# The first four adjacency tiles loaded through ScalarE's DMA queue at the start

## The chip, the cores and the metric

The kernel runs on all 8 cores of one Trainium2 chip, each on its own 1,024 rows of the result; the cores do not talk to each other. The time is device microseconds of the slowest core. The median of three timed runs before the change is 143.77 us (143.3 to 143.93).

## The reference

One graph attention layer over 8,192 nodes with 128 features. `adj` is an 8,192 x 8,192 int32 matrix of zeros and ones with ones on the diagonal.

```python
Wh = h @ W_w.T
si = Wh @ a1
sj = Wh @ a2
e = si[:, None] + sj[None, :]
e = jnp.where(e >= 0, e, NEG_SLOPE * e)          # NEG_SLOPE = 0.2
e_masked = jnp.where(adj == 0, FILL_VAL, e)      # -1e9
alpha = jax.nn.softmax(e_masked, axis=1)
agg = alpha @ Wh
elu = jnp.where(agg > 0, agg, jnp.expm1(agg))
return _layer_norm(h + elu, gamma, beta)
```

## The kernel before

**Tiling.** Core c owns 1,024 rows, turned so that its own rows come first. The sum over neighbours runs over 64 tiles t of 128 nodes. Tile t of the adjacency matrix (transposed, 128 nodes by 1,024 own rows, int32, 512 KB) sits in one of 20 buffers of `adj_sb`; x is loaded in 16 groups of four tiles (`x0` to `x15`, 258 KB each) and stays in SBUF. For each tile VectorE makes the weights `wgt` (L633: the larger of a row of exponentials and a column factor, masked by a bitwise minimum with the adjacency bits), into one of 12 slots; TensorE then multiplies each of eight 128-column blocks of `wgt` with the tile's scaled x (L308, `product`) and adds into PSUM (`acc`). ScalarE scales the x tiles (L485). The projection by W comes only at the end, in the epilogue.

**Loads.** Before the change every load goes out on SyncE's queue, in the order that `loads_of` (L45) writes down: `aw` (the vectors a1, a2 and W, L271), x0, x1, x2, the tail (W transposed, gamma, beta, L262), a0, a1, x3, a2, a3, x4, a4, a5, a6, x5 and so on. Each load has its own semaphore. A tile from a20 on waits in SyncE until VectorE has used the tile that had its buffer (L251); the first 20 go out at once, as fast as the queue takes them. The last 12 tiles are loaded in two column spans (`b`, `c`).

**The opening.** TensorE does empty warm-up products (L296), then multiplies W by a1 and a2 once `aw` is there (L393). ScalarE copies the second of these out of PSUM (L517, its first instruction with data; its function table is loaded ahead of it). VectorE then works through x0, x1 and x2: own scores of x0 (L568), scores of x0, x1 and x2 (L581), the maximum over the first 12 tiles (L589), own scores of x1. TensorE spreads scores and the maximum over partitions by transposes (L303, L314), with warm-up products between. From these come the exponentials (L444, L451), the weights of tile 0, and the first `product`. The waits on x are by group: `dve.wait_ge(x_loaded[n], 16)`.

**Stages.** The running maximum is taken four times, ahead of tiles 0, 12, 24 and 40; at each of the later three ScalarE rescales `acc` (L479). The transposes of the column maxima for these stand ahead of tiles 7, 19 and 35 (`MAX_AT`, L42).

**The end.** The last twelve tiles' products are ordered by block, so that the epilogue of the first blocks (L373 transposes, L385 projections, exponential, layer norm, stores) runs beside the products of the later blocks.

Of the kernel before, what the change touches and what calls it, by code (L numbers as in the profile page):

```python
# [14 lines left out]
P = 128  # L15
# [11 lines left out]
BANKS = OWN // 2  # L27

BUFS = 20
SLOTS = 12  # L30
ENDS = 12
BY_BLOCK = 4
# [12 lines left out]
def loads_of():  # L45

    order = [f"x{n}" for n in range(FIRST_GROUPS)] + ["tail", "a0"]
    for t in range(1, NT - ENDS):
        if t - 1 in X_AT:
            order.append(f"x{X_AT[t - 1]}")  # L50
        order.append(f"a{t}")
    for c in range(len(SPANS)):
        order += [f"{'bc'[c]}{t}" for t in range(NT - ENDS, NT)]
    return order


def pieces_of():

    pieces, first = {}, 0
    for load in loads_of():  # L60
        if load[0] not in "abc":
            continue
        t = int(load[1:])
        c0, c1 = (0, OWN) if load[0] == "a" else SPANS["bc".index(load[0])]
        pieces[load] = (first, t, c0 * P, c1 * P)
        first += P * (c1 - c0) * P
    return pieces
# [5 lines left out]
def stage_of(t):  # L73

    return next(s for s, (t0, t1) in enumerate(STAGES) if t < t1)
# [7 lines left out]
def gat_kernel(nc, x_flat, adj_flat, a_and_w, w_t_and_rows, out):  # L83

    ctx = ExitStack()
    with ctx:
        def sb(name, shape, dt=F32):
            return ctx.enter_context(nc.sbuf_tensor(name, shape, dt))
# [4 lines left out]
        def sem(name):  # L93
            return ctx.enter_context(nc.semaphore(name))

        adj_sb = sb("adj_sb", [P, BUFS, ROWS], I32)
        x_sb = sb("x_sb", [P, NT, DB])
        own_scaled = sb("own_scaled", [P, OWN, DB])
        wgt = sb("wgt", [P, SLOTS, ROWS])
        junk = sb("junk", [P, 4, XB, D])  # L100
# [50 lines left out]
        rows_ready = sem("rows_ready")  # L151
        adj_loaded = [sem(f"adj_loaded{k}") for k in range(BUFS)]
        early_loaded = [sem(f'early_loaded{k}') for k in range(ENDS)]
# [45 lines left out]
        out_ready = sem("out_ready")  # L199
        out_stored = sem("out_stored")  # L200

        def flat(t):
            return t.rearrange("p b o -> p (b o)")

        def acc_of(b):

            k = part_of(b)
            n = b - PARTS[k][0]
            return acc[:, k, n * DB:(n + 1) * DB]
# [6 lines left out]
        def table_of(t):  # L216

            return own_scaled[:, t, :] if t < OWN else x_sb[:, t, :]

        def span(c):  # L220

            return slice(SPANS[c][0] * P, SPANS[c][1] * P)

        def end_sem(t, c):

            return (early_loaded, late_loaded)[c][t - (NT - ENDS)]
# [7 lines left out]
        @block.sync  # L234
        def _(sp):
            def load_x(n):
                first, count = GROUPS[n]
                rows = x_flat[first * P * DB:(first + count) * P * DB].rearrange("(p c) -> p c", p=P)
                sp.dma_start(x_sb[:, first:first + count, :].rearrange("p b k -> p (b k)"), rows).then_inc(  # L239
                    x_loaded[n], 16)  # L240

            pieces = pieces_of()

            def piece(load):
                first, t, c0, c1 = pieces[load]
                return adj_flat[first:first + P * (c1 - c0)].rearrange("(p c) -> p c", p=P)

            def load_adj(t):
                if t >= BUFS:

                    sp.wait_ge(e_ready, t - BUFS + 1)  # L251
                sp.dma_start(adj_sb[:, t % BUFS, :], piece(f"a{t}")).then_inc(adj_loaded[t % BUFS], 16)  # L252

            def load_end(t, c):

                if c == 0:

                    sp.wait_ge(e_ready, t - BUFS + 1)
                sp.dma_start(adj_sb[:, t % BUFS, span(c)], piece(f"{'bc'[c]}{t}")).then_inc(end_sem(t, c), 16)

            def load_tail():
                sp.dma_start(wgb_sb[:, :], w_t_and_rows).then_inc(tail_loaded, 16)  # L262

            def store(k):
                b0, b1 = PARTS[k]

                sp.wait_ge(out_ready, b1)
                rows = out[b0 * P:b1 * P, :].rearrange("(b p) k -> p b k", p=P)
                sp.dma_start(rows, work[:, b0:b1, :]).then_inc(out_stored, 16)

            sp.dma_start(aw_sb[:, :], a_and_w).then_inc(w_loaded, 16)  # L271
            for load in loads_of():
                if load == "tail":
                    load_tail()
                elif load[0] == "x":
                    load_x(int(load[1:]))
                elif load[0] in "bc":
                    load_end(int(load[1:]), "bc".index(load[0]))
                else:
                    load_adj(int(load[1:]))  # L280
            for k in range(len(PARTS)):
                store(k)

            sp.wait_ge(out_stored, 16 * len(PARTS))

        @block.tensor
        def _(pe):
# [19 lines left out]
            def product(t, b):  # L307
                return nc.tensor.matmul(acc_of(b), wgt[:, t % SLOTS, b * P:(b + 1) * P], table_of(t), start=False,  # L308
                                        stop=t == NT - 1, skip_group_check=True)
# [125 lines left out]
        def _(act):  # L435
# [74 lines left out]
            def positive(k):  # L510
                b0, b1 = PARTS[k]
                for b in range(b0, b1):
                    nc.scalar.activation(agg[:, b, :], blocks_of(k, proj_ps[k])[:, b - b0, :], ACT.Relu,  # L513
                                         scale=rden[:, b:b + 1]).then_inc(pos_ready, 1)

            act.wait_ge(v_done, 1)
            nc.scalar.copy(v2_row, v2_ps).then_inc(v_ready, 1)  # L517
            act.wait_ge(si_scored, 1)
# [43 lines left out]
        def _(dve):  # L562
# [68 lines left out]
            def weights(t, part):  # L631
                s = stage_of(t)
                return nc.vector.scalar_tensor_tensor(out=wgt[:, t % SLOTS, part], in0=(p_two, p_one)[s % 2][:, part],  # L633
                                                      scalar=g_cols[:, t:t + 1],
# [3 lines left out]
            def tile(t):  # L638
                if t >= SLOTS:

                    dve.wait_ge(used, t - SLOTS + 1)
                s = stage_of(t)
                if t == STAGES[s][0] > 0:
                    dve.wait_ge(g_ready, s + 1)
                    dve.wait_ge(p_ready, 2 * (s + 1))
                dve.wait_ge(adj_loaded[t % BUFS], 16 * (t // BUFS + 1))
                weights(t, slice(0, ROWS)).then_inc(e_ready, 1)

            def end_tile(t, c):

                dve.wait_ge(used, t - SLOTS + 1)
                dve.wait_ge(end_sem(t, c), 16)
                weights(t, span(c)).then_inc(end_ready, 1)

            def invert(k):
                b0, b1 = PARTS[k]

                dve.wait_ge(sums_taken, k + 1)
                nc.vector.tensor_scalar(den[:, b0:b1], flat(sums[:, b0:b1, D:DB]), TINY, None,
                                        ALU.max).then_inc(den_ready, 1)  # L660
                dve.wait_ge(den_ready, k + 1)
                nc.vector.reciprocal(rden[:, b0:b1], den[:, b0:b1]).then_inc(rden_ready, 1)
# [30 lines left out]
            def variance(k):  # L693
                b0, b1 = PARTS[k]
                dve.wait_ge(mean_ready, b1)
                nc.vector.tensor_scalar(var_eps[:, b0:b1], flat(mean_var[:, b0:b1, 1:2]), EPS, None,  # L696
                                        ALU.add).then_inc(var_ready, 1)
# [117 lines left out]
def build_program(nc):  # L815

    def given(name, shape, dt=F32):
        return nc.dram_tensor(name, shape, dt, kind="ExternalInput").ap()

    x_flat = given("x_flat", [NT * P * DB])  # L820
    adj_flat = given("adj_flat", [NT * P * ROWS], I32)
    a_and_w = given("a_and_w", [D, 2 + D])
    w_t_and_rows = given("w_t_and_rows", [D, D + 2])
    out = nc.dram_tensor("out", [ROWS, D], F32, kind="ExternalOutput").ap()
    gat_kernel(nc, x_flat, adj_flat, a_and_w, w_t_and_rows, out)
# [32 lines left out]
```

## Time and profile before

| | |
|---|---|
| median of the timed runs | 143.77 us (143.3 to 143.93) |
| profiled execution, whole | 144.54 us |
| spans of its 8 cores | 140.3 to 141.8 us |
| busy on the page's core (span 141.7 us): TensorE, VectorE, ScalarE | 130.4, 116.8, 42.8 us |
| moved by DMA | 38.62 MB, mean 273 GB/s |

The profile is of one execution, recorded on every core. A span runs from a core's first to its last instruction; the whole time has a few microseconds around it. The timeline lists instructions with their start and length and, in brackets, how long the engine sat idle before one and what released it. PE is TensorE's matmul, PEld its weight load, DVE VectorE, ACT ScalarE, SPq SyncE's instructions, DMA issues among them. A float32 product counts as two matmul records, so a tile has 16. "To landing" is the time from an issue to the completion of its transfer. The granted clock is a share of full speed. Start times of all rows are in us from the span's start.

### The profile page before, as it was taken

To read this page: it belongs to the slowest core of one execution; us is meant where nothing else is said; L and a number is where in the kernel's file an instruction comes from. 1 tells how busy PE (TensorE), PEld (TensorE's weight loads), DVE (VectorE), ACT (ScalarE), POOL (GpSimd) and SP (SyncE) were. 2 spreads that over 40 slices of the span, in tenths; PEclk is the share of its full clock that TensorE was granted. 3 is DMA by queue.
4 is the path that set the end of the run, shared out by engine and by line. 5 is a ranking of instruction groups with operands and counts; after the bars stand their busy time and mean duration, and the time that the engine had idled before them with its cause. 6 is when DMAs were issued, how large, how long until landed. Compare 5 with 4: busy or idle time off the path is not lost.

```text
span 141.7 us, 2935 instructions; the slowest of 8 cores (140.3 to 141.8 us)
## 1 busy us (share of the span) xinstructions
PE 130.4 (92%) x1091; PEld 123.9 (87%) x1091; DVE 116.8 (82%) x304; ACT 42.8 (30%) x141; POOL 4.6 (3%) x13
## 2 busy tenths in 40 slices
PE   4978999999989899999999899999999999999930
PEld 2746899999989899999998899999999999999910
DVE  0599989899789699878888998778788797968983
ACT  3119500038800026870000026992000000164430
POOL 3001000000000000000000000000000000002121
PEclk9999999999999999999999999999999999999998
DMA  4899999999999999999999999999999999300111
GB/s 105 178 320 307 346 329 329 334 348 313 309 365 305 311 282 313 344 350 323 316 346 329 330 340 291 319 315 302 346 344 276 338 345 295 114 0 0 56 37 56
DMA packets 14637, 38.62 MB, mean 273 GB/s; under 512 B 1568, under 2 KB 4384, under 8 KB 14624
## 3 DMA queue, kind: packets, MB, share of 16 engines
q1 hardware_dynamic: 14624, 38.45, 85.1%
q8 instruction: 8, 0.13, 0.3%
q14 instruction: 5, 0.04, 0.1%
HBM read 37.91 MB, written 0.52 MB: 271 GB/s over the span
## 4 chain that ended last, share of the span: by engine, by line
DMA 39%; PE 38%; SPq 14%; DVE 5%; issue 1%; ACT 1%; DVEq 0%
DMA adj_sb<-adj_flat 39%; PE acc L308 36%; SPq L252 8%; SPq L239 5%; DVE wgt L633 2%; DVE work L702 1%; DVE stats L685 1%; DVE agg L677 1%; DVE work L712 0%; PE p_two L385 0%; ACT work L507 0%; ACT agg L513 0%; PE p_one L385 0%; PE acc L385 0%; SPq L262 0%
## 5 line engine op out<-in xcount | busy, mean ns | idle before, releaser
L308 PE MATMUL acc<-x_sb,wgt 128*128 128x129 f32 x896 | 103.7, 276 | 1.9 <-DVE wgt L633 1.8
L308 PEld LDWEIGHTS acc<-x_sb,wgt 128*128 128x128 f32 x896 | 101.4, 192 | 3.7 <-DVE wgt L633 3.2
L633 DVE SCALAR_TENSOR_TENSOR wgt<-p_one,g_cols,adj_sb 128x1024 f32<-128x1024 f32 (+2 forms) x48 | 47.1, 1014 | 8.4 <-DMA adj_sb<-adj_flat 7.3
L633 DVE SCALAR_TENSOR_TENSOR wgt<-p_two,g_cols,adj_sb 128x1024 f32<-128x1024 f32 (+1 forms) x29 | 35.9, 1245 | 5.1 <-DMA adj_sb<-adj_flat 4.7
L485 ACT ACTIVATE x_sb<-x_sb,q_cols 128x128 f32<-128x128 f32 x56 | 17.2, 420 | 0.1
L308 PEld LDWEIGHTS acc<-own_scaled,wgt 128*128 128x128 f32 x128 | 14.7, 192 | 1.5 <-POOL own_scaled L809 0.9
L308 PE MATMUL acc<-own_scaled,wgt 128*128 128x129 f32 x128 | 15.4, 279 | 0.6 <-ACT x_sb L465 0.5
L581 DVE CUSTOM_DVE_ANT_0 junk<-x_sb,work 128x128 f32<-128x128 f32 x64 | 14.6, 287 | 0.9 <-DMA x_sb<-x_flat 0.8
L451 ACT ACTIVATE g_cols<-gap 128x12 f32<-128x12 f32 (+2 forms) x4 | 0.8, 212 | 43.5 <-DVE gap L602 43.5
L492 ACT COPY sums<-acc 128x258 f32<-128x258 f32 (+2 forms) x4 | 1.5, 375 | 29.4 <-PE acc L308 29.4
L296 PE MATMUL acc<-zeros 128*128 128x387 bf16 x21 | 6.2, 437 | 1.9 <-POOL zeros L805 1.9
L479 ACT ACTIVATE acc<-acc,shrink 128x129 f32<-128x129 f32 x24 | 6.5, 359 | 2.6 <-PE acc L308 2.6
L797 POOL TENSOR_TENSOR rstd<-var_eps,minus_half 128x2 f32<-128x2 f32 (+2 forms) x4 | 2.9, 733 | 123.8 <-DVE var_eps L696 123.8
L296 PEld LDWEIGHTS acc<-zeros 128*128 128x128 bf16 x21 | 2.6, 129 | 3.6 <-POOL zeros L805 1.9
L581 DVE DVE_READ_ACCUMULATOR2_ANT s_cols<- 128x1 f32 x64 | 5.3, 83 | 0.0
L568 DVE CUSTOM_DVE_ANT_0 junk<-x_sb,p_two 128x128 f32<-128x128 f32 x4 | 0.9, 285 | 5.3 <-PE p_two L393 5.3
L444 ACT ACTIVATE p_two<-agg 128x512 f32<-128x512 f32 x4 | 2.4, 600 | 4.8 <-DVE agg L616 4.8
L444 ACT ACTIVATE p_one<-agg 128x512 f32<-128x512 f32 x4 | 2.4, 602 | 4.4 <-DVE agg L616 4.4
L616 DVE TENSOR_SCALAR agg<-si_sb,top 128x512 f32<-128x512 f32 x7 | 3.4, 479 | 0.0
L668 DVE SCALAR_TENSOR_TENSOR work<-work,x_sb 128x256 f32<-128x256 f32 (+2 forms) x4 | 1.7, 424 | 1.2 <-ACT work L507 1.2
L702 DVE SCALAR_TENSOR_TENSOR work<-agg,mean_var,wide_sb 128x128 f32<-128x128 f32 x8 | 2.4, 342 | 0.0
L712 DVE SCALAR_TENSOR_TENSOR work<-work,rstd,wide_sb 128x128 f32<-128x128 f32 x8 | 2.4, 348 | 0.0
(68 smaller groups left out, 46.0 us busy)
## 6 DMA issues: line engine op xcount, KB each, us to landing
adj_sb<-adj_flat SPq DMA_DIRECT2D x52, 512.0 KB, 17.5
x_sb<-x_flat SPq DMA_DIRECT2D x16, 258.0 KB, 16.8
adj_sb<-adj_flat SPq DMA_DIRECT2D x12, 320.0 KB, 15.5
adj_sb<-adj_flat SPq DMA_DIRECT2D x12, 192.0 KB, 11.1
out<-work SPq DMA_DIRECT2D x2, 128.0 KB, 1.9
out<-work SPq DMA_DIRECT2D x1, 192.0 KB, 2.1
aw_sb<-a_and_w SPq DMA_DIRECT2D x1, 65.0 KB, 1.9
wgb_sb<-w_t_and_rows SPq DMA_DIRECT2D x1, 65.0 KB, 5.8
```

Of the source, the lines that this page charges most:

```text
L239: sp.dma_start(x_sb[:, first:first + count, :].rearrange("p b k -> p (b k)"), rows).then_inc(x_loaded[n], 16)
L252: sp.dma_start(adj_sb[:, t % BUFS, :], piece(f"a{t}")).then_inc(adj_loaded[t % BUFS], 16)
L296: nc.tensor.matmul(acc[:, n % BANKS, 0:3 * DB], zeros[:, 0:P], zeros[:, :], start=True, stop=True, skip_group_check=True)
L308: return nc.tensor.matmul(acc_of(b), wgt[:, t % SLOTS, b * P:(b + 1) * P], table_of(t), start=False, stop=t == NT - 1, skip_group_check=True)
L444: nc.scalar.activation((p_two, p_one)[s % 2][:, halves(h)], rise[:, halves(h)], ACT.Exp, scale=SLOPE - 1.0).then_inc(p_ready, 1)
L479: nc.scalar.activation(acc_of(b), acc_of(b), ACT.Copy, scale=shrink[:, s, b:b + 1]).then_inc(rescaled, 1)
L485: nc.scalar.activation(table_of(t)[:, 0:D], x_sb[:, t, 0:D], ACT.Copy, scale=q_cols[:, t:t + 1]).then_inc(scaled, 1)
L581: ins = nc.vector.tensor_tensor_reduce(junk[:, n % 2, k, :], x_sb[:, t, 0:D], v2_row, 1.0, 0.0, ALU.mult, ALU.add, s_cols[:, t:t + 1])
L616: nc.vector.tensor_scalar(rise[:, halves(h)], si, top_of(s), 0.0, ALU.add, ALU.max).then_inc(rise_ready, 1)
L633: return nc.vector.scalar_tensor_tensor(out=wgt[:, t % SLOTS, part], in0=(p_two, p_one)[s % 2][:, part], scalar=g_cols[:, t:t + 1], in1=ad ...
L702: nc.vector.scalar_tensor_tensor(out=work[:, b, :], in0=agg[:, b, :], scalar=mean_var[:, b, 0:1], in1=gamma_sb[:, :], op0=ALU.subtract, op ...
L797: nc.gpsimd.tensor_tensor(rstd[:, b0:b1], var_eps[:, b0:b1], minus_half[:, b0:b1], ALU.pow).then_inc(rstd_ready, 1)
```

## The change

ScalarE issues a0 to a3 as its first four instructions, with no wait, into buffers 0 to 3 and on the same semaphores; SyncE's `load_adj` returns at once for these four. The order of all other loads on SyncE's queue stays. `pieces` and `piece` move out of SyncE's block so that both engines can use them.

```diff
+FIRST_LOADS = 4
...
+        pieces = pieces_of()
+
+        def piece(load):
+            first, t, c0, c1 = pieces[load]
+            return adj_flat[first:first + P * (c1 - c0)].rearrange("(p c) -> p c", p=P)
...
             def load_adj(t):
+                if t < FIRST_LOADS:
+                    return
                 if t >= BUFS:
...
+            for t in range(FIRST_LOADS):
+                act.dma_start(adj_sb[:, t, :], piece(f"a{t}")).then_inc(adj_loaded[t], 16)
             act.wait_ge(v_done, 1)
             nc.scalar.copy(v2_row, v2_ps).then_inc(v_ready, 1)
```

## Rows read from the trace of the kernel before

**Rows 1.** Spans and clock of the cores: core 6.

```profile
core 6: 141.8 us, clock 0.993
```

**Rows 2.** Waits of core 6: engine and line, what for, us, times, longest.

```profile
DVE wgt L633 <- DMA adj_sb<-adj_flat: 12.3, 28, 1.0
...
PEld acc L308 <- DVE wgt L633: 3.0, 6, 0.9
```

**Rows 3.** Chain that ended last, core 6: start us, us, what.

```profile
62.37 16.34 DMA adj_sb<-adj_flat
...
80.15 43.37 PE acc L308 x384
...
133.19 0.52 PE p_one L385 x4
```

**Rows 4.** Timeline of core 6: start us, us, engine, line, operation, idle before.

```profile
5.27 0.27 ACT L517 COPY work<-p_two 128x128 f32<-128x128 f32 x1 [3.26 <-PE p_two L393]
...
5.38 0.29 DVE L568 CUSTOM_DVE_ANT_0 junk<-x_sb,p_two 128x128 f32<-128x128 f32 x1 [5.38 <-PE p_two L393]
...
7.02 1.15 PE L296 MATMUL acc<-zeros 128*128 128x387 bf16 x6
...
8.48 0.29 DVE L581 CUSTOM_DVE_ANT_0 junk<-x_sb,work 128x128 f32<-128x128 f32 x1 [0.48 <-DMA x_sb<-x_flat]
...
9.67 0.32 PE L314 MATMUL p_two<-ident,top 128*128 128x128 f32 x1 [1.51 <-DVE top L589]
...
12.95 13.28 PE L308 MATMUL acc<-own_scaled,wgt 128*128 128x129 f32 x111 [0.53 <-ACT x_sb L465]
...
15.10 1.86 PEld L308 LDWEIGHTS acc<-own_scaled,wgt 128*128 128x128 f32 x16 [0.29 <-DVE wgt L633]
...
17.14 9.01 PEld L308 LDWEIGHTS acc<-own_scaled,wgt 128*128 128x128 f32 x80 [0.18 <-DVE wgt L633]
```

**Rows 5.** Timeline of core 6, 0 to 9 us: table load and SyncE's issues.

```profile
0.72 1.28 ACT L517 ACT_TABLE_LOAD   x1 [0.72 <-PEq L833]
...
0.73 0.38 SPq L271 DMA_DIRECT2D aw_sb<-a_and_w  x1
...
1.16 1.36 SPq L239 DMA_DIRECT2D x_sb<-x_flat  x3
...
3.99 0.89 SPq L239 DMA_DIRECT2D x_sb<-x_flat  x1
```

**Rows 6.** The third x group's load on core 6: issue, and time to landing.

```profile
L239 SPq DMA_DIRECT2D x_sb<-x_flat x1: 432/432/432, 2.1 to 2.1; - x1
...
DMA to landing us min/median/max: 6.4/6.4/6.4
```

**Rows 7.** Stretches of core 6: busy time by engine, granted clock, DMA share, GB/s.

```profile
0.00:2.00 2.00, 0.07 (x1) 0.07 (x2) 0.00 (x0) 1.28 (x1) 1.10 (x8) 1.00 0.09 24
2.00:7.00 5.00, 5.00 (x19) 3.03 (x20) 1.62 (x15) 0.54 (x3) 0.00 (x0) 1.00 0.91 187
7.00:12.00 5.00, 3.25 (x22) 1.91 (x21) 4.45 (x31) 1.32 (x4) 0.00 (x0) 1.00 0.95 307
12.00:80.00 68.00, 65.89 (x566) 63.71 (x564) 60.57 (x161) 21.10 (x73) 0.61 (x1) 1.00 1.00 327
```

**Rows 8.** The page's DMA parts: queue with packets, then loads with KB and landing.

```profile
q1 hardware_dynamic: 14624, 38.45, 85.1%
...
adj_sb<-adj_flat SPq DMA_DIRECT2D x52, 512.0 KB, 17.5
...
x_sb<-x_flat SPq DMA_DIRECT2D x16, 258.0 KB, 16.8
...
aw_sb<-a_and_w SPq DMA_DIRECT2D x1, 65.0 KB, 1.9
```

**Rows 9.** Stretches of core 5 at its end, columns as in rows 7.

```profile
136.50:137.00 0.50, 0.11 (x1) 0.00 (x0) 0.50 (x3) 0.35 (x2) 0.40 (x1) 1.00 0.00 0
...
139.00:140.00 1.00, 0.00 (x0) 0.00 (x0) 0.53 (x2) 0.00 (x0) 0.14 (x1) 0.53 0.00 0
```

More of the change, by code:

```diff
@@ L240, in load_x @@
                     x_loaded[n], 16)
[L242 to L246, printed above, removed]
             def load_adj(t):
+                if t < FIRST_LOADS:
+                    return
                 if t >= BUFS:
```

## The prediction

> **What bounds the kernel now.** I read the cores first, then the busy shares by slice, then the waits, the chain of waits, and last the opening 20 us as a timeline beside the bytes moved in it. Core 6 is one of the slowest at 141.8 us [rows 1]; I work everything on it because its opening is the latest, and the slowest core is the time. In the slices the reader is to see TensorE near full through the whole streaming part, so that only small gaps can be won. The waits say what its small gaps are: VectorE waited 12.3 us in 28 pieces for adjacency tiles, and TensorE's weight loads waited 3.0 us for VectorE's product of them [rows 2]. The chain ends in one unbroken TensorE run from 80.15 us, which began when an adjacency tile had landed at 78.7 (62.37 + 16.34) and VectorE had used it; the third L385 projection closes it at 133.71, and a fixed epilogue follows [rows 3]. So there are two paths to the end: the DMA stream up to the tile behind 80.15 (tile 35, the one after the last column maximum), and TensorE's own work from its first product on. The second has slack. The run of 384 products takes 43.37 us, 0.113 us each [rows 3]. Ahead of 80.15 stand 35 tiles of 16 product passes, 560 x 0.113 = 63.2 us, three transposes at that pace, 0.3, and the two short starts behind VectorE, 0.29 + 0.18 [rows 4]. From the first product at 12.95 that would end at 76.95. It ends at 80.15: **TensorE's start may slip 3.2 us, to 16.15, before it costs anything.**
>
> What sets that start is x, not adjacency. On core 6 VectorE takes up the third x group at 8.48, after waiting 0.48 us for it, and TensorE's first product follows 4.47 us later [rows 4]; that group had been issued at 2.1 and landed 6.4 us on [rows 6]. So break-even for this group is 16.15 - 4.47 = 11.7 us.
>
> **The change part by part.** SyncE loses four issues. Its queue then sends groups x3 on sooner, worth nothing, since the DMA engines already move 327 GB/s at share 1.00 from 12 to 80 us [rows 7] and a request sent earlier only waits longer.
>
> ScalarE gains four issues ahead of its table load. At SyncE's pace (three in 1.36 us, 0.45 each) that is 1.8 us, then the 1.28 us load: free at 3.8 instead of 2.0 [rows 5]. Its first copy starts at 5.27, so 1.5 us of idle hides it [rows 4]. If each were held as long as SyncE's 0.89 us one [rows 5], ScalarE would be free at 5.6; below, x0 lands later than that, so even that end is zero.
>
> Order of the bytes. Every tile from a4 on has the same bytes ahead of it as before, so the stream's landings stay, less whatever the opening gains. x0 to x2 now have 2.1 MB of adjacency beside them that used to come behind. This is the price. In bytes (1 KB taken as 1024): aw 0.067, each x group 0.264, each tile 0.524 MB [rows 8]; aw and three groups make 0.859 MB. Moved so far in core 6: 0.05 MB by 2 us, 0.98 by 7, 2.52 by 12, then 327 GB/s [rows 7]. On that curve 0.859 MB is reached at 6.3 us, and the group landed at 8.5, so a landing is 2.2 us behind its byte count.
> No row shows two data queues side by side: all data went through one [rows 8]. Bounds for x2: its own bytes only, 8.5; behind all four tiles, 2.956 MB, 13.3 + 2.2 = 15.5. Between these I take the order of issue, the nearest row: SyncE issues every 0.45 us from 0.73 [rows 5]; with ScalarE doing the same from about 0.7, x2 goes out fourth on its queue and three whole tiles are requested by then: 2.432 MB, at 11.7, landing 13.9. Two credits: the first tile is issued at about 0.73 where the first x group is at 1.16, so the flow starts 0.4 us sooner [rows 5]; and the engines were only 0.91 and 0.95 busy in 2 to 7 and 7 to 12 us, 0.7 us idle in all, of which a second queue may fill half, 0.3 [rows 7]. x2 lands at 13.2.
>
> aw also goes beside a0. Its landing, 1.9 us after issue at 0.73 [rows 5, 8], can slip by at most one tile at the opening's 187 GB/s, 2.8 us, to 5.4, and the two small products behind it take to about 6.8. x0 behind one tile (0.855 MB, 6.3 + 2.2 - 0.7) lands at 7.8, so x0 covers it.
>
> A rule bears on this place. The Trainium skill, "DMA: Bandwidth & Descriptors", section "Issuing engines are not separate DMA queues", says that transfers started by ScalarE and SyncE run interleaved on the same 16 engines, so that a second issuer saves issue time alone; that speaks against this change, whose issue time was not what bound the opening. The same page's "Queues, rings and completion order" has an engine take turns between its queues packet by packet. No run here shows either yet; what turns would do is the first rival.
>
> The sum. x2 13.2, first product 13.2 + 4.47 = 17.7, which is 4.7 later; 3.2 of that is slack; **+1.5 us**, in the span and in the profiled execution alike (141.8 and 144.54; 2.7 lies around the span). That execution is 0.8 over the median of the timed runs, so I set the difference on the median: 143.77 + 1.5 = 145.3. Both ends: x2 at 15.5 with no credit gives 20.0, +7.0 - 3.2 = +3.8; x2 unmoved gives 0 or what the opening gains, below.
>
> **The rivals.**
> *Packet turns, slower still.* An x group is as many packets as a tile, one for each of 128 partitions, but half the bytes. If the engines alternate by packet, the four DMAs aw to x2 use up exactly as many turns as the four tiles, and x2 lands behind all of them: 13.3 + 2.2 - 0.4 = 15.1, first product 19.6, +3.4: 147.2. For it: nothing in the queue ranks x first. Against: the engines' idle time in the opening may serve both. The turn-taking is what the Trainium skill's "DMA: Bandwidth & Descriptors" states in the section on queues named above.
>
> *Absorbed, no change.* If the two queues share by bytes, 0.86 MB of adjacency goes beside x: 1.72 MB at 9.4, landing about 11; behind two tiles it is 1.908 MB, 10.0 + 2.2 - 0.7 = 11.5. Both are under 11.7; the late start eats slack only, and tile 35 lands as before: 143.8. Against: the order of issue puts three tiles ahead, not two.
>
> *Faster.* The opening is slow: 187 GB/s in 2 to 7 us [rows 7]. If two queues filled it to 327 from 2 us on, 3.32 MB would be moved by 12 instead of 2.52: every landing 2.4 us sooner, x2 included. Half of that is -1.2 on the DMA path, 142.6, and it decides if x2 lands before 10.5. For it: 0.91 is not 1.00. Against: at 0.91 busy the slowness is mostly in the packets, which a second queue does not shorten.
>
> *TensorE's clock falls.* Its warm-up of six after x0 ends at 8.17, and the next work came at 9.67 [rows 4]. With x0 at 7.8 and the same 2.8 us from x0's use at 5.38 to that end, it would end at 10.6, and the column maximum would start 1.19 after x2, at 14.4: 3.8 us of idle. At the end of core 5 the clock was granted in full while TensorE had nothing after about 136.6, and was 0.53 in 139 to 140 [rows 9], so such a gap can bring the low level (1.2 of 2.4 GHz). If the first tile still runs at it, 16 x 0.113 = 1.8 us more: 147.1. Against: 3 us of small transposes and clears before the first product may bring it back.
>
> **How the numbers follow.** Forecast (145.3, own range 144.5 to 146.4) 0.34; packet turns 0.13; clock 0.08; absorbed 0.25; faster 0.20. A measurement of this kernel tells about 0.5%, 0.7 us, from no change. So faster 0.20, same 0.25, slower 0.55. The range takes in the absorbed case, half of the faster one and nearly all of packet turns: 142.5 to 147.3.
>
> **What would show it.** VectorE's third x group should start near 13 instead of 8.5, first products near 17.7 on all cores, and the VectorE waits for adjacency should shrink from 12 us to under 5 with TensorE unbroken from the first tiles on. Wrong if x2 is used before 11.7, if the bytes by 7 us clearly exceed 1.5 MB, or if TensorE still waits for tile 35. A clock below 1.00 between 10 and 20 us would show that rival. ScalarE's table load should end before 5.6.

## The result, and the profile after

The changed kernel takes 147.74 us (median of 6, 147.13 to 148.85) against 143.85 before (median of 6 runs beside it): a ratio of 1.0279, 95% interval 1.0232 to 1.0326, so 3.9 us slower. The forecast was 1.5 us slower, and the range ended at 147.3. The profiled execution took 147.94 us; its slowest core is core 1 with 145.9.

The page after the change, core 1: TensorE's busy tenths in forty slices, the DMA engines' share, and the queues with packets, MB and share.

```profile
PE   4556599999999999999999999999999999999930
...
DMA  4999999999999999999999999999999981000111
...
q1 hardware_dynamic: 14048, 36.35, 76.4%
...
q10 hardware_dynamic: 576, 2.10, 5.1%
```

TensorE is busy 4 to 6 tenths in the first five slices, and from the sixth on it has no gap to see. A second queue, q10, now carries 576 packets: the four tiles with 128 each and one for each of 16 engines and tile.

Timeline of core 1 (start us, us, engine, line; in brackets the idle before it and its releaser), which answers [rows 4] and [rows 5]. Line numbers are those of the changed kernel.

```profile
0.72 2.49 ACTq L520 DMA_DIRECT2D adj_sb<-adj_flat  x4
...
3.25 1.28 ACT L522 ACT_TABLE_LOAD   x1 [3.25 <-issue]
...
6.07 1.22 PE L396 MATMUL p_two<-aw_sb 128*128 128x128 f32 x4 [1.70 <-DMA aw_sb<-a_and_w]
...
9.35 0.29 DVE L573 CUSTOM_DVE_ANT_0 junk<-x_sb,p_two 128x128 f32<-128x128 f32 x1 [9.35 <-DMA x_sb<-x_flat]
...
14.96 0.29 DVE L586 CUSTOM_DVE_ANT_0 junk<-x_sb,work 128x128 f32<-128x128 f32 x1 [1.42 <-DMA x_sb<-x_flat]
...
16.15 0.48 PE L317 MATMUL p_two<-ident,top 128*128 128x128 f32 x1 [2.77 <-DVE top L594]
...
20.32 5.91 PE L311 MATMUL acc<-own_scaled,wgt 128*128 128x129 f32 x43
```

x2 is used at 14.96 instead of 8.48, and the first product starts at 20.32 instead of 12.95. The chain (start us, us, what) answers [rows 3]:

```profile
2.09 12.84 DMA x_sb<-x_flat
...
20.52 13.41 PE acc L311 x112
...
84.73 43.10 PE acc L311 x384
...
137.34 0.52 PE p_one L388 x4
```

The chain used to run through adjacency tiles up to 80 us. Now it goes through one transfer, x2, for 12.84 us, through what the opening does with it, and from the first product on through TensorE alone: 35 tiles from 20.5 to 84.6, the 384 products, and the projection that ended at 133.71 ends at 137.86. The waits (us in total, times, longest) say the same from VectorE's side, as against [rows 2]:

```profile
DVE junk L586 <- DMA x_sb<-x_flat: 2.9, 2, 1.5
...
DVE wgt L638 <- DMA adj_sb<-adj_flat: 2.5, 7, 0.6
```

VectorE waits 2.5 us for adjacency tiles instead of 12.3, and TensorE's weight loads no longer wait for VectorE's weights. The bound has moved from the DMA stream to TensorE's late start.

### The profile page after: what moved, and what is told of

The parts are those of the page before. It is cut to its first block, busy times and chain, and to the rows that moved or that the text cites. A ratio compares the mean times of both kernels' runs of the same rounds, so it can differ in the third digit from the quotient of the medians.

```text
span 145.9 us, 2935 instructions; the slowest of 8 cores (142.8 to 145.9 us)
## 1 busy us (share of the span) xinstructions
PE 131.9 (90%) x1091; PEld 125.3 (86%) x1091; DVE 114.7 (79%) x304; ACT 42.9 (29%) x141; POOL 4.6 (3%) x13
## 4 chain that ended last, share of the span: by engine, by line
PE 83%; DMA 9%; DVE 4%; SPq 1%; ACT 1%; issue 1%; DVEq 0%
PE acc L311 79%; DMA x_sb<-x_flat 9%; PE acc L293 1%; PE acc L299 1%; DVE junk L586 1%; PE p_one L306 1%; DVE work L707 1%; SPq L246 1%; DVE stats L690 1%; DVE agg L682 1%; DVE work L717 0%; PE p_two L388 0%; ACT work L510 0%; PE p_two L317 0%; ACT agg L516 0%
## 5 line engine op out<-in xcount | busy, mean ns | idle before, releaser
L311 PE MATMUL acc<-x_sb,wgt 128*128 128x129 f32 x896 | 102.1, 275 | 0.0
L638 DVE SCALAR_TENSOR_TENSOR wgt<-p_one,g_cols,adj_sb 128x1024 f32<-128x1024 f32 (+2 forms) x48 | 46.2, 1011 | 2.5 <-DMA adj_sb<-adj_flat 2.5
L638 DVE SCALAR_TENSOR_TENSOR wgt<-p_two,g_cols,adj_sb 128x1024 f32<-128x1024 f32 (+1 forms) x29 | 35.1, 1241 | 0.2
L311 PEld LDWEIGHTS acc<-own_scaled,wgt 128*128 128x128 f32 x128 | 15.6, 203 | 0.2 <-issue 0.2
L299 PE MATMUL acc<-zeros 128*128 128x387 bf16 x21 | 7.8, 528 | 1.9 <-POOL zeros L810 1.9
L299 PEld LDWEIGHTS acc<-zeros 128*128 128x128 bf16 x21 | 3.1, 150 | 4.1 <-POOL zeros L810 1.9
L664 DVE TENSOR_SCALAR den<-sums 128x2 f32<-128x2 f32 (+2 forms) x4 | 0.6, 160 | 5.2 <-ACT sums L495 5.2
L306 PEld LDWEIGHTS p_one<-ident,si_cols 128*128 128x128 f32 x8 | 1.4, 219 | 2.9 <-DVE si_cols L573 2.9
L306 PE MATMUL p_one<-ident,si_cols 128*128 128x128 f32 x8 | 2.2, 432 | 1.7 <-DVE si_cols L573 1.7
## 6 DMA issues: line engine op xcount, KB each, us to landing
x_sb<-x_flat SPq DMA_DIRECT2D x16, 258.0 KB, 15.9
```

Of the source, the lines that this page charges most:

```text
L299: nc.tensor.matmul(acc[:, n % BANKS, 0:3 * DB], zeros[:, 0:P], zeros[:, :], start=True, stop=True, skip_group_check=True)
L306: mm = nc.tensor.transpose(p_one[:, b * P:(b + 1) * P], si_cols[:, b:b + 1].broadcast_to([P, P]), ident[:, :])
```

## The experiments

Each kernel ran beside the kernel before on the same chip; ratios are against those runs. "Slowest" is the slowest core of the profiled execution.

**e1_two and e4_three: fewer tiles on the second queue.**

```diff
-FIRST_LOADS = 4
+FIRST_LOADS = 2      # e4_three: 3
```

> Only a0 and a1 go out on ScalarE's queue; a2 and a3 are back on SyncE's. Theory (x0 to x2 are late because the adjacency tiles on the other queue take turns with them, and the slack of 3.2 us is what the delay must exceed): x2 then lands behind two tiles, 1.9 MB, near 10.5 to 11.5 us instead of 12.3 to 15, TensorE's first product near 15 to 16.5, inside the slack: 142.9 to 144.5 us, the same as before or a little faster by what the fuller opening gives the DMA stream. Rival (the harm is the second queue itself or ScalarE's late start, whatever the bytes): at least 146 us.

> a0 to a2 on ScalarE's queue, a3 on SyncE's. Theory: x2 lands behind three tiles at most, 2.4 MB, near 11.7 to 13.5 us, 1.5 us over break-even on the slowest core or less, with some of the clock's loss: 144.5 to 146.5 us, between two and four tiles. Rival (loss independent of the count): as with four, 147.7 us.

Two tiles: 144.63 us against 143.80, ratio 1.0046 (1.0013 to 1.0079). On the profiled cores x2 is used at 9.9 to 12.4 us. Latest is core 7, whose first product starts here:

```profile
16.90 13.35 PE L311 MATMUL acc<-own_scaled,wgt 128*128 128x129 f32 x112 [0.39 <-ACT x_sb L468]
```

That is 0.7 us past the break-even start of 16.15, and the time is 0.8 us up. On the five cores that start inside the slack the run of 384 products begins where it did before, at 78.5 to 80.2 us (78.7 to 80.6 before). Three tiles: 146.42 us, ratio 1.0184 (1.0139 to 1.0229); x2 at 11.5 to 13.8. The loss grows with the count; the second queue as such is not the harm. The theory's upper bounds for two tiles were both too low: 11.5 for x2 by 0.9 on the slowest core, and 144.5 for the time by 0.1.

**e2_order: the same order of bytes on one queue.**

```diff
-    order = [f"x{n}" for n in range(FIRST_GROUPS)] + ["tail", "a0"]
+    order = [f"a{t}" for t in range(4)] + [f"x{n}" for n in range(FIRST_GROUPS)] + ["tail"]
...
+        if t >= 4:
             order.append(f"a{t}")
```

> No second queue: all loads on SyncE's queue as before the change, but a0 to a3 stand ahead of x0, x1 and x2 instead of behind them; ScalarE issues nothing. Theory (bytes ahead of x2 are what counts, not the queue they come by): x2 is used at 13 to 15.5 us, the first product comes near 18 to 20.5, and the time is 146.5 to 149 us. Rival (two queues contend, or ScalarE's four issues hold up the opening): under 145 us, since neither is there.

148.10 us, ratio 1.0313 (1.0261 to 1.0366): as slow as the change, without a second queue and with nothing issued by ScalarE. x2 is used at 14.6 to 15.9. Timeline of core 5, the slowest: ScalarE's table load is back at 0.72, and VectorE's first work on x0 is late.

```profile
0.72 1.28 ACT L518 ACT_TABLE_LOAD   x1 [0.72 <-PEq L834]
...
13.33 0.29 DVE L569 CUSTOM_DVE_ANT_0 junk<-x_sb,p_two 128x128 f32<-128x128 f32 x1 [13.33 <-DMA x_sb<-x_flat]
...
20.34 1.86 PEld L309 LDWEIGHTS acc<-own_scaled,wgt 128*128 128x128 f32 x16 [0.93 <-POOL own_scaled L810]
```

So neither ScalarE's four issues nor contention between two queues is needed for the loss; 2.1 MB ahead of x0 to x2 is enough.

**e3_warm: TensorE kept busy while it waits.**

```diff
-            warm(7)
+            warm(11)
...
-            warm(4)
+            warm(14)
             spread(0)
-            warm(6)
+            warm(22)
```

> The changed kernel with more warm-up products in the opening (11, 14 and 22 instead of 7, 4 and 6), so that TensorE is not idle while it waits for aw, x0 and x2. Theory (the lost clock makes up about 1 to 1.8 us of the loss, beside x2's lateness): first products at full pace (0.11 us each from the start), x2 to first product back to about 4.5 us, time 145.7 to 146.8 us. Rival (the low level of the clock costs nothing, as TensorE waits anyway): 147.4 to 148 us, unchanged.

146.54 us, ratio 1.0197 (1.0160 to 1.0233), 1.2 us less than the changed kernel. x2 is as late as there (12.5 to 14.9). Timeline of core 7, as late as the changed kernel's core 1:

```profile
14.93 0.29 DVE L586 CUSTOM_DVE_ANT_0 junk<-x_sb,work 128x128 f32<-128x128 f32 x1 [1.18 <-DMA x_sb<-x_flat]
...
19.39 10.83 PE L311 MATMUL acc<-own_scaled,wgt 128*128 128x129 f32 x89 [0.52 <-ACT x_sb L468]
```

From x2 to the first product it is 4.46 us again, on seven of eight cores, where the changed kernel's core 1 took 5.36. What the clock did there shows in its first products against later ones, TensorE's groups by shape on core 1 (count, then busy us and mean ns) from 20.3 to 22 us and from 24 to 26 us:

```profile
L311 PE MATMUL acc<-own_scaled,wgt 128*128 128x129 f32 x8 | 1.9, 422 | 0.0
```

```profile
L311 PE MATMUL acc<-own_scaled,wgt 128*128 128x129 f32 x20 | 2.4, 275 | 0.0
```

422 ns each, then 275 ns. On core 0 the granted clock itself shows it (stretches; busy time with counts by engine, granted clock, DMA share, GB/s); its first product starts at 17.69:

```profile
16.00:18.00 2.00, 2.00 (x8) 1.24 (x7) 1.84 (x4) 1.83 (x6) 0.61 (x1) 0.50 1.06 346
...
18.00:20.00 2.00, 2.00 (x13) 2.00 (x13) 2.00 (x10) 2.00 (x8) 0.00 (x0) 0.63 0.89 319
...
20.00:22.00 2.00, 2.00 (x20) 2.00 (x19) 2.00 (x4) 1.03 (x4) 0.00 (x0) 1.00 1.00 325
```

At 0.50, the 1.2 GHz level of 2.4, TensorE goes into its products; at a mean of 0.63, 13 passes fall into 2 us, at 1.00 it is 20. Before, on core 6, its longest wait after the first warm-up was 1.5 us [rows 4]; here core 1 waited 1.7 us for aw, 1.7 for x0's scores and 2.8 for x2's. Keeping it busy gave 1.2 us back of the 3.9 (the two intervals only just touch); the other 2.7 us stay with TensorE kept busy and go with x2's lateness: core 7 of this run starts 3.2 us past the 16.15.

**e6_halves: the same bytes in twice as many packets.** Each of the four tiles as two transfers of 512 columns, 2 KB a packet, with a second semaphore each.

```diff
-                act.dma_start(adj_sb[:, t, :], piece(f"a{t}")).then_inc(adj_loaded[t], 16)
+                act.dma_start(adj_sb[:, t, 0:HALF], piece(f"a{t}")[:, 0:HALF]).then_inc(adj_loaded[t], 16)
+                act.dma_start(adj_sb[:, t, HALF:ROWS], piece(f"a{t}")[:, HALF:ROWS]).then_inc(half_loaded[t], 16)
```

> The four tiles again on ScalarE's queue, but each as two transfers of half its columns, so twice the packets of half the bytes (2 KB instead of 4 KB). Theory (the DMA engines alternate between the two queues packet by packet): x2 now lands beside half the adjacency bytes, like two whole tiles, used at 10 to 12.5 us; 144.2 to 145.3 us as with two tiles. Rival (the queues share by bytes, or whatever was requested first is moved first): x2 at 12.3 to 15 us and 147 to 148.5 us as with four whole tiles.

144.47 us, ratio 1.0046 (1.0019 to 1.0074), the same as with two whole tiles, though the queue still holds four. x2 is used at 9.9 to 12.3; the latest, core 7:

```profile
12.27 0.29 DVE L588 CUSTOM_DVE_ANT_0 junk<-x_sb,work 128x128 f32<-128x128 f32 x1 [0.77 <-DMA x_sb<-x_flat]
```

That alone would also fit loads that are served in the order of their requests, since only three halves had been requested ahead of x2, and so would e7_eight below. The packets of the two queues settle it. Core 1 of the changed kernel from 5 to 13 us, then core 7 of this run from 5 to 12 us (packets, MB, share of 16 engines):

```profile
q10 hardware_dynamic: 414, 1.51, 63.2%
q1 hardware_dynamic: 449, 0.75, 35.0%
```

```profile
q10 hardware_dynamic: 611, 1.12, 49.8%
q1 hardware_dynamic: 618, 0.96, 42.9%
```

Both times the two queues moved nearly the same number of packets, and the bytes followed the size of the packets. What the queues share is turns, not bytes: the same 2.1 MB with half the bytes to a turn let x2 through about 2.5 us sooner.

**e7_eight: more behind the same turns.**

```diff
-FIRST_LOADS = 4
+FIRST_LOADS = 8
```

> a0 to a7 on ScalarE's queue. Theory (packet turns): aw and x0 to x2 have as many packets as four tiles, so tiles five to eight come behind x2 and do not delay it: x2 used at 12.3 to 15.2 us as with four, 147.2 to 148.5 us. Rival (all that the other queue was given early goes ahead of x2): about 1.6 us more per tile, x2 at 17 to 21 us and 150 us or more.

147.69 us, ratio 1.0241 (1.0200 to 1.0282), no slower than with four. Timeline of core 5, the slowest:

```profile
0.72 5.96 ACTq L520 DMA_DIRECT2D adj_sb<-adj_flat  x8
...
6.71 1.28 ACT L522 ACT_TABLE_LOAD   x1 [6.71 <-issue]
...
14.99 0.29 DVE L586 CUSTOM_DVE_ANT_0 junk<-x_sb,work 128x128 f32<-128x128 f32 x1 [1.81 <-DMA x_sb<-x_flat]
```

ScalarE issues for 6 us and its table load ends at 8.0, and still x2 is used at 14.99, as with four tiles. Tiles five to eight find no packet of aw, x0, x1 or x2 left to delay.

**e5_one, e8_xsplit and e9_xtwo: tries at a version faster than both.** One tile on ScalarE's queue; x1 alone on it; x1, a0 and a1 on it.

```diff
 # e5_one
-FIRST_LOADS = 4
+FIRST_LOADS = 1
...
 # e8_xsplit: the kernel before, and
+            act.dma_start(x_sb[:, XB:2 * XB, :].rearrange("p b k -> p (b k)"),
+                          x_flat[XB * P * DB:2 * XB * P * DB].rearrange("(p c) -> p c", p=P)).then_inc(x_loaded[1], 16)
             act.wait_ge(v_done, 1)
...
 # e9_xtwo: the issue of x1 as in e8_xsplit, and then
+            for t in range(2):
+                act.dma_start(adj_sb[:, t, :], piece(f"a{t}")).then_inc(adj_loaded[t], 16)
```

> Only a0 on ScalarE's queue. Theory (packet turns with 3.2 us of slack): one tile beside aw and x0, x2 used at 9 to 10.5 us, the first product at 13.5 to 15, well inside the slack; the slower core of each pair gets no more bytes than before, so no gain either: 143.3 to 144.3 us. Rival (the opening is so slow that any filling by a second queue brings the DMA stream on): 142 to 143 us.

> The kernel before with x1 alone on ScalarE's queue and every adjacency tile on SyncE's, a try at the gain of a second queue without its price: x0 to x2 have only each other beside them. Theory (the slower core of each pair sets the time and gets no more bytes in the opening): x2 used at 7.5 to 8.5 us, 143.2 to 144.2 us, no change. Rival (the second queue fills the opening on all cores): the DMA stream comes 0.5 to 1.4 us sooner, 142.4 to 143.2 us.

> x1, then a0 and a1, on ScalarE's queue; x0, x2 and all else on SyncE's: a try at a version faster than both. Theory (packet turns): SyncE's aw, x0 and x2 are 24 packets an engine and meet x1 and a0 and a1, also 24, so x2 lands beside at most two tiles less x1's own turns, used at 9 to 11.5 us, inside the slack; the opening is fuller on one core of each pair only, so 143.2 to 144.4 us, no better than x1 alone. Rival (two queues for longer fill the opening on all cores): 142.3 to 143.1 us.

e5_one: 143.46 us against 143.77, ratio 0.9978 (0.9944 to 1.0011), no difference that can be told; its first products start at 13.1 to 16.1, all inside the slack. e9_xtwo: 143.81 against 143.82, ratio 0.9986 (0.9962 to 1.0009), also none. e8_xsplit: 143.30 against 143.77, ratio 0.9967 (0.9939 to 0.9994), 0.3% faster, with an interval that ends just under 1. It lies in the band expected for no change and is the best of all here. It moves 1.01 to 1.11 MB by 7 us, core by core, against 0.95 to 1.03 before. Whether that makes a gain, or chance made the best of three tries, stays open.

## Why the prediction was wrong

**The slack: right.** Predicted: TensorE's start may slip 3.2 us, to 16.15, and 4.47 us lie between x2 and it. In the chains of two kernels that start late at full clock, e2_order's core 5 (first product 20.34) and e3_warm's core 7 (19.39), the run of 384 products begins and the projection closes at

```profile
84.53 43.10 PE acc L309 x384
...
137.12 0.52 PE p_one L386 x4
```

```profile
83.59 43.10 PE acc L311 x384
...
136.19 0.52 PE p_one L388 x4
```

so 117.3 us lie between the first product and the end of the projection both times (137.64 and 136.71). The 133.7 of before less 117.3 is 16.4, against 16.15 forecast.

**x2's landing: the step that failed.** I forecast 13.2 from the order of issue, three whole tiles ahead, less 0.7 of credits. It is used at 12.3 to 15.0, and the slowest core sets the time. On core 1 the third x group and a3 were issued together and landed together:

```profile
L246 SPq DMA_DIRECT2D x_sb<-x_flat x1: 1051/1051/1051, 2.1 to 2.1; - x1
...
DMA to landing us min/median/max: 12.8/12.8/12.8
```

```profile
L520 ACTq DMA_DIRECT2D adj_sb<-adj_flat x1: 1094/1094/1094, 2.1 to 2.1; - x1
...
DMA to landing us min/median/max: 13.2/13.2/13.2
```

14.9 and 15.3 us. In the same way a0 landed at 7.0 before x0 at 9.2, a1 at 9.6, x1 at 12.6, a2 at 13.1: one tile for each transfer ahead of and including x2, four in all. That is the packet-turns rival, which put x2 at 15.1 and which I had given 0.13 (its 147.2 us falls 0.5 short; it has no term for the clock). The packet counts beside e6_halves show the turns, and e7_eight agrees. The order of request, which I took, puts three tiles ahead of x2 with three and with four alike, but e4_three has x2 at 11.5 to 13.8 and is 1.3 us faster.

On the four faster cores the first product did start at 17.6 to 17.9, beside the 17.7 forecast, but that is luck: x2 was used there 0.4 to 0.9 us before 13.2, and from it to the product it took 4.8 to 5.4 us instead of 4.47.

By the Trainium skill, "DMA: Bandwidth & Descriptors", section "Queues, rings and completion order", an engine alternates between the queues with work for it; the landings and the packet counts (414 and 449 on core 1) agree. Whether a turn is one packet of the profile or all eight that a transfer has on one engine, these runs don't separate: half tiles halve both.

**The credits: missed in kind.** I took 0.3 us for a fuller opening, the same on all cores. The opening did get fuller, but mostly on half of them. Stretch 2 to 7 us of core 0 before, core 1 before, core 0 after and core 1 after (the last figures are clock, DMA share, GB/s):

```profile
2.00:7.00 5.00, 5.00 (x21) 3.05 (x22) 1.73 (x17) 0.60 (x4) 0.00 (x0) 1.00 0.78 183
```

```profile
2.00:7.00 5.00, 5.00 (x21) 3.06 (x22) 1.73 (x17) 0.60 (x4) 0.00 (x0) 1.00 0.91 192
```

```profile
2.00:7.00 5.00, 4.38 (x15) 2.17 (x15) 0.00 (x0) 1.55 (x2) 0.00 (x0) 1.00 0.91 264
```

```profile
2.00:7.00 5.00, 3.30 (x11) 1.73 (x12) 0.00 (x0) 1.28 (x1) 0.00 (x0) 1.00 0.95 207
```

Cores 0 and 1 together went from 375 to 471 GB/s, but core 0 took nearly all of it; the pairs 2 and 3, 4 and 5, 6 and 7 part the same way after (224 and 277, 214 and 281, 225 and 280). The slower four have their x2 at 14.0 to 15.0, the faster four at 12.3 to 12.8, and the time is the slowest's. I worked on one core and moved it as a typical one.

That cores share by these pairs is read from the numbers alone; no run here changed one core of a pair. Nor does it take a second queue. In e2_order, with one, the same stretch gives the pairs 219 and 191, 202 and 242, 246 and 181, 194 and 244; in e8_xsplit, with two queues but every tile requested after x0 to x2, it gives 217 and 211, 219 and 208, 211 and 211, 198 and 206. The parting goes with tiles early in the opening. The rule of the Trainium skill cited ahead, in "DMA: Bandwidth & Descriptors", section "Issuing engines are not separate DMA queues", that a second issuer saves issue time alone, is not settled by this: cores 0 and 1 together rose from 375 to 410 by the order of the loads (e2_order) and to 471 with two queues, and how much of the last 61 is saved issue time no run here shows.

**The clock: right in mechanism, wrong as an alternative.** I priced it at 1.8 us with a chance of 0.08, as a case beside packet turns. It is no alternative to them: in the changed kernel the late x groups left TensorE idle, and the two costs add. It costs 1.2 us in the median (e3_warm). Lateness does not bring it every time: e2_order's core 5 used x2 at 15.87, its clock was at 1.00 again from 18 us on, and its first product came the usual 4.47 later. The two together make the miss on core 1: x2 6.48 us later than core 6's before, 0.89 more from there to the first product, less 3.2 of slack, is 4.2; the projection ends 4.15 later. My term for x2 was 4.7 - 3.2 = 1.5; on that core it measured 6.5 - 3.2 = 3.3, and the clock's 0.9 came on top.

**The rest.** ScalarE's issues took 2.2 to 2.9 us, not 1.8, and its load ended at 4.5 on core 1, under the 5.6 I had allowed: free, as forecast, and e2_order is no faster without them. aw slipped more than the one tile I allowed (TensorE waited for it until 6.67 on core 4, not 5.4), hidden by x0 as said, which was used at 7.3 to 9.5. VectorE's waits for adjacency fell to 2.5 us on core 1, and to 5.8 at most, where I had said under 5; the absorbed and the faster case both fell with x2 used after 11.7 on every core.

## What to carry to other kernels

Before moving loads to a second queue, list by their consumer which bytes the opening waits for, and count turns: a transfer of small packets beside one of large packets loses the bytes of the large ones, turn for turn, so what is needed first should have nothing beside it (or only equally urgent loads, as in e8_xsplit). Put the delay against the slack of the engine that it starts, and add what its idle time costs in clock: such terms can come together and are then to be summed, not weighed as alternatives. Where the time is the slowest core's, give a changed transfer's term for the slowest core, not for a typical one.

## What the runs showed that I had not expected

With adjacency tiles early in the opening the two cores of a pair moved very different amounts, with two queues (264 and 207 GB/s on cores 0 and 1) and with one (219 and 191 in e2_order), where before both were within 10 GB/s of each other. Which core gained changed from run to run: of cores 0 and 1 it was core 0 after the change and core 1 in e3_warm (220 and 279). And the granted clock that the trace shows can stay at 1.00 where the products do not: core 1 of the changed kernel shows 1.00 in every stretch of the opening while its first products took 422 ns each, 275 four microseconds later. The products' own length is the surer sign.
